# A two-batch perceiver block: shorter FP6 quantisation, reordered heads of the second batch, and a block-turned FFN weight

**Profiler page.** One profiled execution on the slowest core, in us unless ns is written; L12 is line 12 of the kernel. 1 busy time (PEld: TensorE's weight loads), 2 busy tenths in 40 slices (PEclk: granted clock), 3 DMA queues, 4 the chain that ended last, 5 costly groups with the idle time before them and its releaser, 6 DMA issues.

```text
span 350.0 us, 7487 instructions
## 1 busy us (share of the span) xinstructions
PE 338.5 (97%) x2603; PEld 269.3 (77%) x2603; DVE 260.4 (74%) x464; ACT 250.5 (72%) x1162; POOL 48.9 (14%) x60
## 2 busy tenths in 40 slices
PE   7989999999999999999999989999999999979986
PEld 7878788888888888888886778688888888545455
DVE  2898879977997899689756964488655655556894
ACT  3456498887888888877887687678898998934200
POOL 8002011111113102111111130111111111100000
DMA  8997902395259643963496639382634344910001
GB/s 268 285 280 181 251 30 62 97 216 139 70 127 200 143 97 95 224 196 91 123 196 200 207 99 205 85 273 71 202 93 111 101 115 107 322 63 3 0 0 60
DMA packets 41702, 49.78 MB, mean 142 GB/s; under 512 B 5048, under 2 KB 22720, under 8 KB 41536
## 3 DMA queue, kind: packets, MB, share of 16 engines
q1 hardware_dynamic: 41648, 49.30, 54.8%
q10 hardware_dynamic: 16, 0.00, 0.0%
HBM read 23.60 MB, written 0.52 MB: 69 GB/s over the span
## 4 chain that ended last, share of the span: by engine, by line
PE 84%; DVE 7%; ACT 6%; issue 2%; POOL 0%; POOLq 0%; DVEq 0%
PE score L822 13%; PE att L829 8%; PE proj L746 7%; PE proj L745 7%; PE proj L744 7%; PE proj L754 7%; PE proj L756 7%; PE proj L755 7%; ACT ex L678 3%; PE score L796 2%; PE score L769 2%; PE att L769 1%; DVE negmax L1378 1%; PE score L1004 1%; PE att L851 1%
## 5 line engine op out<-in xcount | busy, mean ns | idle before, releaser
L678 ACT ACTIVATE ex<-score,negmax 128x128 f32<-128x128 f32 x512 | 181.3, 387 | 42.5 <-DVE negmax L1378 42.1
L678 ACT ACTIVATION_READ_ACCUMULATOR ex<-score,negmax 128x1 f32 x512 | 115.7, 226 | 0.0
L1378 DVE TENSOR_REDUCE negmax<-score 128x4 f32<-128x512 f32 x128 | 86.5, 682 | 35.8 <-PE score L822 35.8
L482 POOL TENSOR_TENSOR vn<-v,rsums 128x512 f32<-128x512 f32 x31 | 33.6, 1083 | 227.1 <-DVE rsums L1388 227.1
L754 PE MATMUL proj<-wkv_hi,ctxT_hi 128*128 128x512 f32 (+1 forms) x144 | 53.5, 371 | 0.0
L756 PE MATMUL proj<-wkv_hi,ctxT_lo 128*128 128x512 f32 (+1 forms) x144 | 53.2, 369 | 0.0
L755 PE MATMUL proj<-wkv_lo,ctxT_hi 128*128 128x512 f32 (+1 forms) x144 | 53.1, 369 | 0.0
L746 PE MATMUL proj<-ctxT_hi,wkv_lo 128*128 128x512 f32 x120 | 47.5, 396 | 0.0
L745 PE MATMUL proj<-ctxT_lo,wkv_hi 128*128 128x512 f32 x120 | 47.5, 396 | 0.0
L744 PE MATMUL proj<-ctxT_hi,wkv_hi 128*128 128x512 f32 x120 | 47.4, 395 | 0.0
L822 PE MATMUL score<-q1S,kS 128*128 128x256 f32 x192 | 36.2, 307 | 0.0
(11 more groups left out here) (263 smaller groups left out, 435.0 us busy)
## 6 DMA issues: line engine op xcount, KB each, us to landing
kS<-k_hi SPq DMA_DIRECT2D x120, 64.0 KB, 2.1
kS<-k_hi SPq DMA_DIRECT2D x60, 128.0 KB, 2.4
kS<-k_lo SPq DMA_DIRECT2D x58, 128.0 KB, 2.3
raw<-in_ctx SPq DMA_DIRECT2D x28, 256.0 KB, 5.1
raw<-in_ctx SPq DMA_DIRECT2D x1, 1024.0 KB, 5.0
ex<-in_L_xattn_Wkv SPq DMA_DIRECT2D x2, 512.0 KB, 7.0
v<-in_L_xattn_Wq SPq DMA_DIRECT2D x1, 1024.0 KB, 10.2
ex<-in_L_xattn_Wkv SPq DMA_DIRECT2D x1, 1024.0 KB, 9.6
```

The lines of the kernel that those rows point to most:

```text
L482: nc.gpsimd.tensor_tensor(vn[:, q % 2].rearrange("p t (j d) -> p t j d", j=HG), v[:, u % 2, :, m * P:(m + 1) * P].rearrange("p t (j d) -> ...
L678: ins = nc.scalar.activation(ex[:, q % 2, t, j], score[t][:, j * TQ:(j + 1) * TQ], ACT.Exp, bias=negmax[:, t, j:j + 1], accum_out=sums[:, ...
L1378: nc.vector.tensor_reduce(negmax[:, t], score[t][:].rearrange("p (j q) -> p j q", j=HG), AX.X, ALU.max, negate=True).then_inc(maxed, 1)
```

**Starting point.**

| quantity | before |
|---|---|
| median of 3 runs | 353.25 us (352.16 to 353.30) |
| profiled execution | 351.75 us, span 350.0 us |
| granted TensorE clock over the span | 1.000 |
| TensorE (PE) busy | 338.5 us, 97% |
| VectorE (DVE) busy | 260.4 us, 74% |
| ScalarE (ACT) busy | 250.5 us, 72% |
| chain that ended last | PE 84%, DVE 7%, ACT 6% |
| 0 to 45 us: PE, DVE, ACT busy | 41.7, 32.8, 21.8 us |
| 45 to 314 us (slots) | 264.9, 201.2, 220.2 us |
| 314 to 350 us (tail) | 32.0, 26.5, 8.5 us |

**Computes.**

```python
def _mx_quantize(t, eps=1e-30):
    blocks = t.reshape(rows, K // 32, 32)
    scales = jnp.maximum(jnp.max(jnp.abs(blocks), axis=-1) / 7.5, eps)
    q = _nearest_on_grid(blocks / scales[..., None], _GRID)   # FP6 E2M3, ties to the lower value
    return (q, scales)

def _L0_xattn_ref(input, encoded_features, Wq, bq, Wkv, bkv, Wo, bo):
    ...
    scores = jnp.einsum('bhqd,bhkd->bhqk', q, k) / math.sqrt(D)
    attn = jax.nn.softmax(scores, axis=2)
    out = jnp.einsum('bhqk,bhkd->bhqd', attn, v)

def _L0_attn_ref(x, Wq, Wk, Wv, Wo, bo):
    ...
    local_out = _local_attn(lq, lk, lv)            # 4 heads, causal mask, window 128
    global_out = _causal_linear_attn(gq, gk, gv)   # 12 heads, blocks of 64
    ...
    return attn @ Wo + bo

def _L0_ffn_ref(x, weight, bias):
    xq, xs = _mx_quantize(x2)
    wq, ws = _mx_quantize(w2)
    xd = (xq * xs[..., None]).reshape(x2.shape)
    wd = (wq * ws[..., None]).reshape(w2.shape)
    return xd @ wd.T + bias

x = x + _L0_xattn_ref(_layernorm(x), ctx_1024, ...)
x = x + _L0_attn_ref(_layernorm(x), ...)
x = x + _L0_ffn_ref(_layernorm(x), ...)
```

**Patch.** The quantisation is rewritten from 13 steps to 11: the power of two is multiplied by the rounding constant in the same instruction that clips it, and two candidate roundings and a minimum take the place of the correction for ties. The FFN weight is loaded as four transfers so that 32x32 blocks stand where a block-wise transpose of VectorE turns them into the layout that the FFN wants; the TensorE transposes and the copies out of their banks are gone, and the features of the weight are taken in the order 4m + k, so the quantised rows are read with a stride of four elements. The first batch's normalisation stands in slot 75, not 76. In the tail the order of the heads of batch 1 is changed on TensorE, ScalarE and VectorE, one `keep_clock` is gone, the mask matmul takes rounded (fp32r) operands made by ScalarE, and the bias of batch 1's rows is added by GpSimd, not by a matmul.

```diff
@@ -29,10 +29,12 @@
...
 GW = GG * P
-NEG = -3.0e38
+NEG = -2.0 ** 126
 QB = 32
 FP6_MAX = 7.5
-ROUND = 1.5 * 2.0 ** 20
+ROUND = 1.25 * 2.0 ** 20
+NEXT = 1.0 + 2.0 ** -23
 PLANES = 3
@@ -62,8 +64,6 @@
...
             plan[slot_of(u, 3, 2)] = ("V", 3, u + 1)
-    for r, g in enumerate((19, 35, 51, 67)):
-        plan[g] = ("W", r, None)
@@ -82,12 +82,13 @@
...
 K_ORDER = [p for p in ORDER if p[0] == "K"]
-W_DRAINED = NUM["W", C - 1, None] + 1
 LAST_OF_WKV = max(NUM[p] for p in ORDER if p[0] in "KVY") + 1
...
-QUANT_STEPS = 13
+QUANT_STEPS = 11
 QUANT_SLOTS = [g for g in range(3, ALL_SLOTS) if g % 8 != 5][:QUANT_STEPS * C]
+WEIGHT_TURN = (62, 64, 65, 67)
 QUANT_AT = {g: divmod(n, QUANT_STEPS) for n, g in enumerate(QUANT_SLOTS)}
@@ -97,7 +98,7 @@
...
 RESIDUAL = 74
-NORMALISE = 76
+NORMALISE = 75
 NORM_T, NORM_T_OUT = 77, 78
@@ -191,7 +192,8 @@
...
         lk_blocks = sb("lk_blocks", [P, LH, TQ])
-        spare = sb("spare", [P, E])
+        mask_ops = sb("mask_ops", [P, 2, P], F32R)
+        spare = sb("spare", [P, E - 2 * P])
         qS = (q0S, q1S)
@@ -309,6 +311,12 @@
...
+        fW_blocks = fW.rearrange("(d j) (i r) -> i j d r", j=D, i=HG)
+        weight_blocks = fw[:].rearrange("p t (q r) -> p (t q) r", r=P)
+        weight_chunk = fw[:].rearrange("p t (q a k) -> p k (t q) a", k=C, a=D)
+        rows_chunk = [xn[:, b].rearrange("p (m k) -> p k m", k=C) for b in range(B)]
         def turned_at(c, u):
@@ -402,7 +410,8 @@
...
             sp.wait_ge(cols_ready, 2)
-            sp.dma_start(fw[:], weight(fW)).then_inc(fw_loaded, 16)
+            for i in range(HG):
+                sp.dma_start(weight_blocks[head_rows(i)], fW_blocks[i]).then_inc(fw_loaded, 16)
             sp.wait_ge(done["bias_added"], B)
@@ -524,12 +533,14 @@
...
                 if LQK in slots:
-                    pool.wait_ge(drained, W_DRAINED)
+                    pool.wait_ge(done["w_turned"], C)
                     attn_ready(0)
...
             ffn_power(0)
+            pool.wait_ge(done["rows_kept"], 1)
+            add_bias(1, 1)
             ffn_power(1)
@@ -613,7 +624,7 @@
...
                 if b == 0:
-                    act.wait_ge(drained, W_DRAINED)
+                    act.wait_ge(done["w_turned"], C)
                 nc.scalar.activation(gqk[b][HALF:P], gqk_bank[b][HALF:P, 0:GW], ACT.Relu, scale=-1.0
@@ -707,6 +718,9 @@
...
+            act.wait_ge(consts, 8)
+            nc.scalar.activation(mask_ops[:, 0], ident[:], ACT.Copy).then_inc(done["mask_ops"], 1)
+            nc.scalar.activation(mask_ops[:, 1], causal[:], ACT.Copy).then_inc(done["mask_ops"], 1)
             norm_T_out(1)
@@ -719,9 +733,9 @@
...
             gq_T_out(1)
+            glob_out(1)
             dots_T_out(1)
             loc_out(1)
-            glob_out(1)
             quant_T_out(0)
@@ -755,13 +769,6 @@
...
                                            start=False, stop=c == C - 1)
-                ins.then_inc(piece, 1)
-            def weight_rows(r):
-                pe.wait_ge(done["w_quant"], r + 1)
-                bank = bank_of["W", r, None]
-                for c in range(C):
-                    ins = nc.tensor.transpose(bank[:, c * P:(c + 1) * P], fw[:, r, c * P:(c + 1) * P], ident[:])
                 ins.then_inc(piece, 1)
@@ -855,12 +862,13 @@
...
                 pe.wait_ge(done["norm_ready"], b + 1)
-                transposed_rows(b, normT_bank[b], done["norm_T"], done["norm_T_half"])
-            def transposed_rows(b, bank, ready, half_ready):
+                transposed_rows(b, [xn[:, b, c * P:(c + 1) * P] for c in range(C)],
+                                normT_bank[b], done["norm_T"], done["norm_T_half"])
+            def transposed_rows(b, chunks, bank, ready, half_ready):
                 for c in range(C):
                     to = late_bank if b and c >= C // 2 else bank
-                    ins = nc.tensor.transpose(to[:, c * P:(c + 1) * P], xn[:, b, c * P:(c + 1) * P], ident[:])
+                    ins = nc.tensor.transpose(to[:, c * P:(c + 1) * P], chunks[c], ident[:])
                     if b and c == C // 2 - 1:
@@ -918,9 +926,9 @@
...
-                pe.wait_ge(consts, 8)
-                nc.tensor.matmul(dots_bank[1][:].rearrange("p (j k) -> p j k", j=LH), ident[:],
-                                 causal[:].unsqueeze(1).to_broadcast([P, LH, P]), start=True, stop=False)
+                pe.wait_ge(done["mask_ops"], 2)
+                nc.tensor.matmul(dots_bank[1][:].rearrange("p (j k) -> p j k", j=LH), mask_ops[:, 0],
+                                 mask_ops[:, 1].unsqueeze(1).to_broadcast([P, LH, P]), start=True, stop=False)
@@ -971,11 +979,9 @@
...
-                pe.wait_ge(done["rows_kept"], 1)
+                pe.wait_ge(done["bias_added"], B + 2)
                 pe.wait_ge(done["gv_out"], B)
-                pe.wait_ge(abo_loaded, 16)
                 nc.tensor.matmul(self_bank[1][:], ident[:], xt[:, 1], start=True, stop=False)
-                nc.tensor.matmul(self_bank[1][:], ident[:], bias_rows[:, 1], start=False, stop=False)
@@ -985,13 +991,14 @@
...
                     ins = nc.tensor.matmul(self_bank[b][:], attnT[b][:, m], aWo_sb[:, m],
-                                           start=m == 0 and b == 0, stop=m == C - 1)
-                if m == C - 1:
+                                           start=m == 0 and b == 0, stop=m == (0 if b else C - 1))
+                if m == (0 if b else C - 1):
                     ins.then_inc(done["self_proj"], 1)
...
                 pe.wait_ge(done["quantised"], b + 1)
-                transposed_rows(b, quantT_bank[b], done["quant_T"], done["quant_T_half"])
+                transposed_rows(b, [rows_chunk[b][:, c] for c in range(C)],
+                                quantT_bank[b], done["quant_T"], done["quant_T_half"])
@@ -1019,10 +1026,8 @@
...
                         keys(index, u)
-                    elif kind in "VY":
+                    else:
                         values(index, u, kind)
-                    else:
-                        weight_rows(index)
                 if t == UT - 1 and q:
@@ -1056,6 +1061,7 @@
...
             last = QUARTERS - 1
+            pe.wait_ge(done["w_turned"], C)
             cross(1, range(C - 2, C - 1))
@@ -1069,20 +1075,19 @@
...
             global_qk(1, range(C))
+            global_v(1)
             dots_mask()
             dots(1)
-            global_v(1)
+            kv(1)
             local_v(1)
-            kv(1)
+            gq_T(1)
             self_rows()
-            gq_T(1)
+            global_heads(1)
             dots_T(1)
-            pe.wait_ge(done["lv_out"], B)
-            keep_clock(1, att[1], xt_filler)
+            self_proj(1, range(1, 2))
             local_heads(1)
-            global_heads(1)
+            self_proj(1, range(2, C))
             self_proj(1, range(0, 1))
-            self_proj(1, range(1, C))
@@ -1125,14 +1130,13 @@
...
                     4: lambda: V.tensor_scalar(p2.bitcast(I32), y.bitcast(I32), 0x7F800000, None, ALU.bitwise_and),
-                    5: lambda: V.tensor_scalar(p2, p2, 1.0, None, ALU.max),
-                    6: lambda: V.scalar_tensor_tensor(t, p2, ROUND, y, ALU.mult, ALU.add),
-                    7: lambda: V.scalar_tensor_tensor(t, p2, ROUND, t, ALU.mult, ALU.subtract),
-                    8: lambda: V.scalar_tensor_tensor(y, t, -1.0, y, ALU.mult, ALU.subtract),
-                    9: lambda: V.scalar_tensor_tensor(y, y, 16.0, p2, ALU.mult, ALU.is_ge),
-                    10: lambda: V.tensor_tensor(y, y, p2, ALU.mult),
-                    11: lambda: V.scalar_tensor_tensor(t, y, 0.125, t, ALU.mult, ALU.add),
-                    12: lambda: V.scalar_tensor_tensor(by_block(src), by_block(t), -1.0, wide(scale),
+                    5: lambda: V.tensor_scalar(p2, p2, 1.0, ROUND, ALU.max, ALU.mult),
+                    6: lambda: V.tensor_tensor(t, p2, y, ALU.add),
+                    7: lambda: V.scalar_tensor_tensor(y, p2, NEXT, y, ALU.mult, ALU.add),
+                    8: lambda: V.scalar_tensor_tensor(t, t, NEXT, y, ALU.mult, ALU.min),
+                    9: lambda: V.scalar_tensor_tensor(t, p2, NEXT, t, ALU.mult, ALU.subtract),
+                    10: lambda: V.scalar_tensor_tensor(by_block(src), by_block(t), -1.0, wide(scale),
                                                        ALU.mult, ALU.mult),
@@ -1185,11 +1189,6 @@
...
                                         ).then_inc(drained, 1)
-            def drain_W(r):
-                dve.wait_ge(piece, NUM["W", r, None] + 1)
-                nc.vector.tensor_copy(wdT[:, :, r * P:(r + 1) * P],
-                                      bank_of["W", r, None][:].rearrange("p (c o) -> p c o", c=C)).then_inc(drained, 1)
@@ -1234,13 +1233,18 @@
...
                 if row == 0 and step == 0:
-                    dve.wait_ge(fw_loaded, 16)
+                    dve.wait_ge(fw_loaded, 16 * HG)
                 elif step == 0:
...
```

(18 more changed lines are left out.)

**Effect.** The edit saved 1.5% of the run time.

| quantity | before | after |
|---|---|---|
| median of 4 runs each | 352.71 us (352.03 to 353.30) | 347.37 us (347.18 to 347.48) |
| ratio after / before, 95% interval | | 0.9849 (0.9825 to 0.9873) |
| profiled execution, its span | 351.75 us, 350.0 us | 347.47 us, 345.7 us |
| granted TensorE clock | 1.000 | 1.000 |
| loop and what precedes it, to the variance of batch 1 | 310.65 us | 308.71 us |

The change takes 5.3 us off by the medians, 1.5%. The last two lines split these 4.3 us: 1.9 us up to the start of batch 1's first variance, 2.3 us behind it.

A forecast was written before the change was run, and what follows sets the result against it. The prediction took TensorE to bound the kernel where most of the change acts, busy for 97% of the span. Loop 3.0 us plus tail 2.0 us gave 5.0 us, from 353.25 to 348.3 us, range 345.8 to 350.8 us.

The forecast's parts named there:

- The tail: Behind the last context slot: earlier batch 1 statistics shorten it by 2.0 us; the second quantisation's saving stays hidden.
- The statistics of batch 1: In the tail: they start 2.0 us sooner than 332.62, with VectorE's idle 1.00 us filled and batch 1's projection sooner.
- The quantised rows: In the tail: batch 1's are ready at 339.2 us, before at 342.57; the twenty filler matmuls end at 341.0.
- the second quantisation's saving: In the tail: about 1.4 us from two fewer steps, hidden because the transposes queue behind the twenty filler matmuls.
- The normalisation: In the loop: one slot earlier, it should end the 1.6 us in which TensorE waits for the first batch's rows.
- The weight's transposes: In the loop: removing sixteen TensorE transposes of the FFN weight saves 2.4 us of engine time.
- The loop as a whole: Weight transposes removed and normalisation one slot earlier: at most 4.0 us together, counted as 3.0 us.
- allowance of 1.0 us for other waits: In the loop: 3.0 us counted of 4.0, as VectorE waits for the weight and freed TensorE time is partly lost.
- The shorter weight quantisation: In the loop: VectorE loses eight steps of about 0.7 us, so it should not become the limit; no gain counted.
- The load in 512-byte pieces: In the loop: the weight arrives in 512-byte pieces and VectorE already waits for it a little; no separate size.
- The rival: In the rearranged heads: granted clock falls to 1.2 GHz, doubling about 9 us of TensorE; about 357 us; slower has chance 0.03.

**Why the forecast was right in its sum and wrong in one of its terms.**

The forecast was 348.3 us with a range of 345.8 to 350.8 us, from 5.0 us of gain; the kernel went from 352.71 to 347.37 us, 5.3 us less. The gain has two main causes. The first batch's normalisation, taken a slot sooner, ended a wait of 1.57 us, the only gap of TensorE in the 35.4 us around it (busy for 33.83 us from 170.0 to 205.4 us): the group of slots with it took 10.46 us before and 8.67 us after, and with the normalisation put back alone the kernel took 348.73 us, 1.4 us more. The other cause is that the rearranged heads of the second batch end its projection sooner: with the old heads put back alone the kernel took 348.84 us, 1.5 us more by the medians and 1.92 us more in the trace's tail. The rest comes from the shorter quantisation, 1.30 us of the tail, and from the weight that TensorE no longer turns, 0.9 us by the medians.

**The tail, forecast 2.0 us: it gave 2.32 us, by the steps of the forecast.** The statistics of batch 1 were to start 2.0 us sooner; counted from the first variance of that batch they start 1.95 us sooner (20.02 us behind it against 21.97 us). The quantised rows were to be ready 1.8 us ahead of the end of the twenty filler matmuls, and were ready 1.5 us ahead (337.23 against 338.72). So the second quantisation's saving was hidden, as foretold: with ten filler matmuls in place of twenty the transposes of those rows waited for VectorE, and the tail was 1.14 us shorter. What the forecast left unsaid is how the heads and the quantisation share the 2.32 us. TensorE transposes the quantised rows of batch 0 when it is done with batch 1's projection and when the rows are ready; the later of the two counts. From the first variance of batch 1 these transposes start after

| kernel | start of the transposes | TensorE's wait for the rows | first to last row |
|---|---|---|---|
| before: old heads, 13 steps | 22.11 us | 0.22 us | 36.78 us |
| old heads, 11 steps | 21.73 us | none | 36.38 us |
| new heads, 13 steps | 20.99 us | 1.01 us | 35.76 us |
| after: new heads, 11 steps | 19.81 us | none | 34.46 us |

Before the change the two were over nearly together, so shortening one alone uncovers the other: the quantisation alone gives 0.40 us, the heads alone 1.02 us, both 2.32 us. Removed from the kernel after, the heads are worth 1.92 us and the quantisation 1.30 us.

**The normalisation, forecast up to 1.6 us: right.** It gave 1.79 us on TensorE's marks. It was kept nearly whole, because TensorE has hardly a gap behind it that could take it up (after, it was busy for 50.00 of 50.00 us from 200 to 250 us): with the normalisation put back, 1.58 us of the 1.79 us were still there at the end of the loop.

**The weight's transposes, forecast up to 2.4 us: this is the term that was mis-sized.** The 2.4 us was the busy time of a group of sixteen short matmuls. They took 0.44 us for four, 1.76 us in all. The Trainium skill, in "Perfetto Trace Analysis", section "Identifying the Most-Contended Engine", warns that matmul busy time is not a good measure of how close TensorE is to its limit, because matmuls are pipelined, and takes the busy time of the weight loads as a better one. This case's trace agrees: the weight loads of the same sixteen matmuls were busy for 1.8 us in the kernel before (groups by line and form, whole span: busy us, mean ns, idle us before them),

```profile
L764 PEld LDWEIGHTS proj<-ident,fw 128*128 128x128 f32 x16 | 1.8, 140 | 0.0
```

and the distance between two fixed marks says 8.67 us with four of them against 8.23 us without. How much of the 1.76 us arrived depends on what it is compared with. With TensorE turning the weight again the kernel took 348.25 us, 0.9 us more than after and 1.1 us more than a kernel with the same load of the weight and no transposes; in the traces, from slot 7 to slot 75, the latter gained 1.68 us on the kernel before and the one with the transposes nothing.

**The loop as a whole, forecast 3.0 us out of at most 4.0: between 1.9 and 3.0 us.** The traces give 1.94 us up to batch 1's first variance; the medians less the tail give 3.0 us (5.34 less 2.32), since the traced execution of the kernel before was 1.0 us faster than its median. The transposes and the normalisation are worth 3.55 us on the marks; in the traced execution after, about 1.1 us of it was lost in three groups of slots between 27 and 51, and 0.5 us in slots 108 to 111, where TensorE waited 0.28 us for VectorE's key-value products. So the forecast's allowance of 1.0 us for other waits was of the right kind, and that it met the medians so well is in part luck. The shorter weight quantisation, to which the forecast gave nothing, gave nothing in the traces: with 13 steps again no group of slots between 7 and 67 took more than 8.26 us. By the medians that kernel was 2.5 us slower, of which the tail explains 1.3 us; the other 1.2 us were seen in medians only, over runs that spread from 347.98 to 351.30 us, two of them with a granted clock of 0.995, and it is not settled where they lie.

**The load in 512-byte pieces, forecast to take a little: nothing by the medians, up to 1.7 us by the traces.** The stall was far longer than expected, 4.3 us against 0.6 us: four transfers were issued one behind the other over 3.4 us, the last was there 3.0 us later than the single one had been, and VectorE came to it 0.7 us sooner. With the load in long rows and the stall gone the kernel, run for its time only since its weight then stands in the wrong places, took 347.19 us against 347.37 us. TensorE lost 0.55 us of the 4.3 us at once, far less than VectorE's own start times would say (its next copy of values came at 49.43 us against 48.00 us before, after a lead of 0.72 us: 2.2 us lost). But from there to slot 67 TensorE took 1.2 us longer than in the kernel with the long rows. Over both stretches together that is 1.74 us; with stalls of 1.7 to 3.1 us in other kernels it was 0.02 to 0.95 us. The trace of the kernel with the long rows ends level with that of after because it had lost 1.66 us to another wait before its weight's load was even issued. So the load may cost more than the two medians show; no run settles it.

**The rival, a fall of the granted clock from 2.4 to 1.2 GHz, did not come.** The clock was granted at 1.000 over the whole span in all four runs after, with one filler less. With ten filler matmuls fewer as well it was 1.000 in five of six executions; the sixth had 0.995 and took 348.41 us, against 345.13 to 346.11 us of the others.

On the turn itself, the Trainium skill in "VectorE: DVE Perf Modes", section "Rules for kernel authors", names VectorE's transpose as the fastest for 32x32 blocks within a bank. Here one turn of 128x512 in such blocks took 1.08 us of VectorE, in place of 0.44 us of TensorE and 0.68 us of VectorE for the copy, 1.12 us together; so it was hardly faster as such, and what it gave came from leaving the engine that had no gap.

**What to carry to other kernels.**

Take what a group of short matmuls costs from the distance between two fixed marks of TensorE, with and without them, not from its busy time: here 0.44 us for four against 0.6 us. In a kernel whose bounding engine has no gap, look first for the few single waits of that engine; moving one step of another engine a slot ahead gave 1.8 us here in the trace and 1.4 us by the medians, against 0.9 us by the medians for taking sixteen matmuls away. Before two parts of a chain are shortened, find which of them gates and what stands behind both: the shorter quantisation was worth 0.4 us behind the old heads and 1.3 us behind the new ones, and 1.1 us more lay hidden until half of the fillers were gone. Compare traces stretch by stretch before calling a stall free: two kernels that ended within 0.2 us of each other differed by 1.7 us in the stretch that mattered, and one of them had lost as much earlier for another reason.

**What the runs showed of the hardware that was not expected.**

A stall of 4.3 us on an in-order VectorE cost the TensorE that it feeds 0.55 us up to the next mark, and stalls of 1.7 to 3.1 us at the same place cost it nothing there. In the stretch of four slots that ends at 167.25 us of the kernel before, VectorE was busy for 8.22 of 8.22 us, and TensorE still kept the 8.22 us that a group of four slots takes it elsewhere:

```profile
159.03:167.25 8.22, 8.22 (x69) 6.79 (x68) 8.22 (x15) 6.48 (x29) 1.05 (x1) 1.00 0.35 88
```

(columns: stretch, length, busy us of PE, PEld, DVE, ACT and POOL with their instructions, granted clock, DMA share, GB/s). An engine that is full need not be the one that bounds.
